# Loading the first image ahead of the constants, and normalising it before weights and tables are prepared

## The diff under test

SyncE issues image 0 first, then the matrices and the vectors, which count on a new semaphore `mats`; the rest of the constants follow in the order of before. TensorE, ScalarE and VectorE wait for `mats` (and image 0, and GpSimd's clears) and do the first norm; their part of the preparation stands behind it, with the waits that it had, and the constants' count is two transfers lower. TensorE also waits for the end of the norm before its four products, which use the norm's banks of PSUM. SyncE copies stacks 0 and 1 of image 0 after the norm, and waits for the end of the preparation before stack 2, which overwrites constants in `DU`. In VectorE's stream the class is defined ahead of the preparation instead of behind it; its methods are the same. The diff, without those moved lines:

```diff
@@ def image_steps(eng):
-    begin_with = eng.begin
-    begin_with(0)
-    first_norm(eng, 0, 0)
     step(eng, 0, 0, search=False, stream=False, older=False, fin=False)
...
@@ SyncE
-        for dst, src in ((m_all[:], mats), (v_all[:], vecs), (fc1s[:], fc1), (gates[:], gate),
+        sp.dma_start(X[0][:], x[0]).then_inc(x_loaded[0], 16)
+        sp.dma_start(m_all[:], mats).then_inc(S["mats"], 16)
+        sp.dma_start(v_all[:], vecs).then_inc(S["mats"], 16)
+        for dst, src in ((fc1s[:], fc1), (gates[:], gate),
                          (winxs, winx), (convws[:, 0:2], convw[:, 0:2]), (b1s[:], b1)):
             sp.dma_start(dst, src).then_inc(S["consts"], 16)
...
-        sp.dma_start(X[0][:], x[0]).then_inc(x_loaded[0], 16)
         sp.wait_ge(S["border_zero"], 5)
...
-        image_steps(Sync())
+        mover = Sync()
+        mover.begin(0)
+        mover.stack(0, 0, 0)
+        mover.stack(0, 0, 1)
+        sp.wait_ge(S["prep_vec"], 7)
+        sp.wait_ge(S["prep_mm"], 4)
+        sp.wait_ge(S["tables_done"], 12)
+        sp.wait_ge(S["bits_made"], ROUNDS + 2)
+        sp.wait_ge(S["b2_parts"], 6)
+        mover.stack(0, 0, 2)
+        image_steps(mover)
@@ ScalarE
-        act.wait_ge(S["consts"], 16 * 19)
-        nc.scalar.activation(a_exp, V["A_log"], ACT.Exp).then_inc(S["prep_exp"], 1)
-        act.wait_ge(S["prep_done"], 4)
+        act.wait_ge(S["mats"], 32)
         act.wait_ge(S["border_zero"], 5)
...
-        image_steps(Scalar())
+        scalar = Scalar()
+        scalar.begin(0)
+        first_norm(scalar, 0, 0)
+        nc.scalar.activation(a_exp, V["A_log"], ACT.Exp).then_inc(S["prep_exp"], 1)
+        act.wait_ge(S["prep_done"], 4)
+        act.wait_ge(S["consts"], 16 * 17)
+        image_steps(scalar)
@@ VectorE
-        dve.wait_ge(S["consts"], 16 * 19)
+        dve.wait_ge(S["mats"], 32)
+        dve.wait_ge(S["border_zero"], 5)
...
+        vector = Vector()
+        vector.begin(0)
+        first_norm(vector, 0, 0)
+
+        dve.wait_ge(S["consts"], 16 * 17)
         dve.wait_ge(S["ints"], 8)
         for dx in range(3):
...
-        image_steps(Vector())
+        image_steps(vector)
@@ TensorE
-        pe.wait_ge(S["consts"], 16 * 19)
-        pe.wait_ge(S["prep_vec"], 7)
...
+        pe.wait_ge(S["mats"], 32)
...
-        image_steps(Tensor())
+        tensor = Tensor()
+        tensor.begin(0)
+        first_norm(tensor, 0, 0)
+
+        pe.wait_ge(S["consts"], 16 * 17)
+        pe.wait_ge(S["prep_vec"], 7)
+        pe.wait_ge(S["xn"], 2 * TH)
+        pe.wait_ge(S["ln1"], TH)
...
+        pe.wait_ge(S["weights"], 32)
+        image_steps(tensor)
```

More of the change, by code:

```diff
@@ L1302, in whole @@
     OT = [sb(f"OT{i}", [128, 3 * 128]) for i in range(2)]
-    names = ("consts ints prep_exp prep_vec prep_mm prep_done border_zero b2_parts tables_done bits_made weights "
+    names = ("mats consts ints prep_exp prep_vec prep_mm prep_done border_zero b2_parts tables_done bits_made weights "
              "cen1_pe sq1 var1_pe ln1 rstd1 xn xs conv_pe u z_pe zs "
@@ L1716, in _ @@
-        dve.wait_ge(S["prep_vec"], 7)
-        dve.wait_ge(S["prep_done"], 4)
+        dve.wait_ge(S["mats"], 32)
         dve.wait_ge(S["border_zero"], 5)
@@ L1985, in weigh @@
                                 ALU.mult).then_inc(S["bank6_clear"], 1)
-        image_steps(Vector())
+        vector = Vector()
+        vector.begin(0)
+        first_norm(vector, 0, 0)
+        dve.wait_ge(S["consts"], 16 * 17)
+        dve.wait_ge(S["ints"], 8)
+        for dx in range(3):
+            v.tensor_tensor(wconv[:, :, dx, :], winxs, convws[:, :, dx, :], ALU.mult).then_inc(S["prep_vec"], 1)
+        v.tensor_scalar(skipped[:], M["CEN32"], V["Dp"], None, ALU.mult).then_inc(S["prep_vec"], 1)
@@ new lines, in _ @@
+        v.tensor_scalar(projw, M["PROJ"], V["norm_w"], None, ALU.mult).then_inc(S["prep_vec"], 1)
+        v.tensor_scalar(fc2_neg, V["fc2_b"], -1.0, None, ALU.mult).then_inc(S["prep_vec"], 1)
+        dve.wait_ge(S["prep_exp"], 1)
+        v.tensor_scalar(a_neg, a_exp, -1.0, None, ALU.mult).then_inc(S["prep_vec"], 1)
+        dve.wait_ge(S["prep_mm"], 4)
+        v.tensor_copy(wdelta[:], psum[:, 0, 0:128]).then_inc(S["prep_done"], 1)
+        v.tensor_copy(projc[:], psum[:, 2, 0:128]).then_inc(S["prep_done"], 1)
@@ new lines, in _ @@
+        v.tensor_tensor(proj_c, psum[:, 4, 0:1], V["proj_b"], ALU.add).then_inc(S["prep_done"], 1)
+        v.tensor_copy(gatec[:], psum[:, 6, 0:E]).then_inc(S["prep_done"], 1)
+        nd = S["tables_done"]
+        v.tensor_copy(nval[:], token).then_inc(nd, 1)
+        v.tensor_scalar(less, ints[0:SP_].rearrange("p i e -> p (i e)"), 0, None, ALU.is_lt).then_inc(nd, 1)
+        dve.wait_ge(nd, 2)
+        v.tensor_scalar(ints, ints, E - 1, None, ALU.bitwise_and).then_inc(nd, 1)
+        dve.wait_ge(nd, 3)
@@ new lines, in _ @@
+        v.tensor_scalar(sums[:], ints[0:SP_].rearrange("p i e -> p (i e)"), 0, None, ALU.is_equal).then_inc(nd, 1)
+        dve.wait_ge(nd, 4)
+        v.tensor_tensor(before_it[:], sums[:], less, ALU.mult).then_inc(nd, 1)
+        v.tensor_scalar(pairs, pairs, 31, None, ALU.bitwise_and).then_inc(nd, 1)
+        dve.wait_ge(nd, 6)
+        v.tensor_scalar(pick[:], pairs[0:80], 0, None, ALU.is_equal).then_inc(nd, 1)
+        v.tensor_copy(at_q, iota_q[:]).then_inc(nd, 1)
+        v.tensor_copy(at_r, iota_r[:]).then_inc(nd, 1)
@@ new lines, in _ @@
+        v.tensor_copy(later[:], order).then_inc(nd, 1)
+        v.tensor_copy(own[:, 0:1], place).then_inc(nd, 1)
+        v.tensor_scalar(own[:, 1:2], place, float(SPARE - 1), None, ALU.add).then_inc(nd, 1)
+        for r in range(ROUNDS + 1):
+            v.tensor_scalar(bits[:, r], fours, float(2 ** (BITS - 2 - 2 * r)) if r < ROUNDS else 0.0,
+                            float(shifted_eight(r - 1)) if r else 0.0, ALU.mult, ALU.add).then_inc(S["bits_made"], 1)
+        v.memset(cnt[:, 3:11], CAP).then_inc(S["bits_made"], 1)
@@ new lines, in _ @@
+        dve.wait_ge(S["bits_made"], ROUNDS + 2)
+        v.tensor_copy(b2p[:], b2s).then_inc(S["b2_parts"], 1)
+        dve.wait_ge(S["b2_parts"], 1)
+        v.tensor_tensor(b2t, b2s, b2p[:], ALU.subtract).then_inc(S["b2_parts"], 1)
+        dve.wait_ge(S["b2_parts"], 2)
+        v.tensor_copy(b2p[32:64, :], b2t[32:64, :]).then_inc(S["b2_parts"], 1)
+        v.tensor_copy(b2p[64:80, :], b2t[64:80, :]).then_inc(S["b2_parts"], 1)
+        dve.wait_ge(S["b2_parts"], 4)
+        v.tensor_tensor(b2s[64:80, :], b2t[64:80, :], b2p[64:80, :], ALU.subtract).then_inc(S["b2_parts"], 1)
@@ L1989, in _ @@
+        dve.wait_ge(S["b2_parts"], 5)
+        v.tensor_copy(b2p[64:80, :], b2s[64:80, :]).then_inc(S["b2_parts"], 1)
+        dve.wait_ge(nd, 12)
+        dve.wait_ge(S["b2_parts"], 6)
+        dve.wait_ge(S["prep_vec"], 7)
+        dve.wait_ge(S["prep_done"], 4)
+        dve.wait_ge(S["border_zero"], 5)
+        image_steps(vector)
     @block.tensor
@@ L2234, in flip @@
                 last.then_inc(S["bank6_pe"], 1)
-        image_steps(Tensor())
+        tensor = Tensor()
[5 more added lines that the diff above has]
+        pe.wait_ge(S["ln1"], TH)
+        mm(psum[:, 0, 0:128], M["WXT"][0:32], M["WDTT"][0:32], start=True, stop=True).then_inc(S["prep_mm"], 1)
+        mm(psum[:, 2, 0:128], M["CEN128"], projw, start=True, stop=True).then_inc(S["prep_mm"], 1)
+        mm(psum[:, 4, 0:1], M["PROJ"], V["norm_b"], start=True, stop=True).then_inc(S["prep_mm"], 1)
+        mm(psum[:, 6, 0:E], M["CEN128"], gates[:], start=True, stop=True).then_inc(S["prep_mm"], 1)
+        pe.wait_ge(S["prep_done"], 4)
+        pe.wait_ge(S["border_zero"], 5)
+        pe.wait_ge(S["tables_done"], 7)
+        pe.wait_ge(S["b2_parts"], 6)
+        pe.wait_ge(S["weights"], 32)
+        image_steps(tensor)
 def kernel(**inputs):
```

## What the kernel has to compute

```python
def _ln_c(v, eps=1e-06):                 # norm over the channels of a pixel
    m = jnp.mean(v, axis=1, keepdims=True)
    s = jnp.var(v, axis=1, keepdims=True)
    return (v - m) / jnp.sqrt(s + eps)

# block 1, for every image
xs = layernorm(_ln_c(x) as tokens, norm_w, norm_b)
z  = mean(xs over the tokens);  se = sigmoid(relu(z @ fc1_w + fc1_b) @ fc2_w + fc2_b)
outs = [ss2d(quarter k of the channels of xs, k, ...) for k in range(4)]
       # product, 3x3 convolution per channel, silu, a scan over the 2304 pixels, norm, gate, product
xm = concatenate(outs) * skip_scale * xs * se
x  = x + layernorm(xm, norm_w, norm_b) @ proj_w + proj_b
# block 2, for every image: 16 experts; each takes its 288 best tokens, two products with a gelu
# between them, weighted and added to the token's row
```

## Where the time went without the edit

| what | value |
|---|---|
| timed runs, median of 3 | 2634.8 us (2620.71 to 2643.83) |
| profiled execution, its own time | 2596.3 us |
| its span, first to last instruction | 2594.5 us |
| mean granted clock of TensorE | 0.891 |
| busy: TensorE, VectorE, ScalarE, GpSimd | 76%, 68%, 61%, 61% of the span |
| start of the first matmul of the norm of image 0 | 23.18 us |
| start of the first matmul of the convolution of image 0 | 58.41 us |

### One profiled run, no edit

The page is one execution under the profiler, slowest core; times in us unless marked ns, Lnnn a source line. Parts: engine busy times, 40 slices in busy tenths (PEclk is TensorE's granted clock), DMA queues, the critical chain, the costliest instruction groups (busy, mean ns, idle before and its releaser), DMA issues.

```text
span 2594.5 us, 42471 instructions
## 1 busy us (share of the span) xinstructions
PE 1981.0 (76%) x12104; PEld 1172.4 (45%) x12104; DVE 1768.4 (68%) x4446; ACT 1588.1 (61%) x3118; POOL 1573.4 (61%) x1169
## 2 busy tenths in 40 slices
PE   3776978888888888888888888788888888856442
PEld 1333444454545445444545444444445454544331
DVE  2469696868778696958787786958687877755000
ACT  2444476766767576766767676767667776644321
POOL 0000266766666676756676667767676766676863
PEclk8998799999989899989999899999999998965555
DMA  3131335454444545453554445454535544434332
GB/s 105 40 94 35 84 70 113 92 120 94 92 95 95 123 99 127 97 126 79 100 124 82 107 97 126 101 123 93 132 81 109 119 88 96 86 71 88 51 67 52
DMA packets 275590, 244.90 MB, mean 94 GB/s; under 512 B 46240, under 2 KB 245264, under 8 KB 273040
## 3 DMA queue, kind: packets, MB, share of 16 engines
q0 software_dynamic: 101376, 80.29, 22.6%
q1 hardware_dynamic: 173968, 161.69, 21.2%
HBM read 83.71 MB, written 99.16 MB: 70 GB/s over the span
## 4 chain that ended last, share of the span: by engine, by line
PE 38%; DVE 24%; issue 12%; ACT 9%; DMA 7%; SPq 6%; POOL 4%; DVEq 0%; POOLq 0%; ACTq 0%
PE psum L1996 10%; PE psum L2021 7%; DVE hots L1872 5%; SPq L1359 4%; PE psum L2214 3%; PE psum L2065 3%; DVE XS L1790 3%; POOL acc_dram L1463 2%; ACT XT L1650 2%; PE psum L2030 2%; PE psum L2066 2%; DVE U L1799 2%; PE psum L2225 2%; DMA acc_dram<-Y,IDA 2%; PE psum L2208 1%
## 5 line engine op out<-in xcount | busy, mean ns | idle before, releaser
L1463 POOL DMA_INDIRECT acc_dram<-Y,IDA x512 | 860.7, 1681 | 451.7 <-issue 162.6
L1444 POOL DMA_INDIRECT G<-rows_dram,IDX x512 | 540.0, 1055 | 458.5 <-issue 434.9
L1872 DVE TENSOR_SCALAR_CACHE_REDUCE hots<-A,cand 96x384 f32<-96x384 f32 x720 | 401.5, 605 | 33.9 <-ACT A L1585 27.2
L1983 DVE TENSOR_TENSOR Y<-psum,GT 128x256 f32<-128x256 f32 x256 | 107.8, 421 | 235.0 <-PE psum L2225 194.8
L1996 PE MATMUL psum<-U,m_all 128*128 128x384 f32 x576 | 237.0, 541 | 32.9 <-DVE U L1804 21.4
L1996 PE MATMUL psum<-SQ,m_all 128*128 128x384 f32 x576 | 226.9, 520 | 23.4 <-ACT SQ L1502 9.9
L2214 PE MATMUL psum<-XG,w1s 128*128 128x256 f32 x512 | 186.6, 449 | 56.5 <-DVE hots L1938 24.5
L1637 ACT ACTIVATE PH<-psum,b1s 128x288 f32<-128x288 f32 x256 | 127.0, 496 | 146.5 <-PE psum L2215 144.7
L2021 PE MATMUL psum<-stack,wconv 96*32 96x384 f32 x1536 | 178.3, 587 | 21.5 <-DMA stack<-XS 21.3
L2208 PE MATMUL psum<-m_all,G 128*128 128x128 f32 x512 | 115.1, 309 | 97.7 <-DMA G<-rows_dram,IDX 56.9
L2225 PE MATMUL psum<-w2s,PH 128*128 128x128 f32 x1024 | 180.2, 305 | 0.0
(11 more groups left out here) (205 smaller groups left out, 4755.1 us busy)
## 6 DMA issues: line engine op xcount, KB each, us to landing
stack<-XS SPq DMA_DIRECT2D x384, 100.0 KB
rows_dram<-XT SPq DMA_DIRECT2D x16, 1296.0 KB
X<-in_x SPq DMA_DIRECT2D x16, 1152.0 KB, 10.4
acc_dram<-XT SPq DMA_DIRECT2D x16, 1152.0 KB, 6.3
FT<-acc_dram SPq DMA_DIRECT2D x96, 192.0 KB
out<-OT SPq DMA_DIRECT2D x96, 192.0 KB
DH<-XS SPq DMA_DIRECT2D x96, 100.0 KB
DU<-XS SPq DMA_DIRECT2D x96, 100.0 KB
```

The source lines that it names most:

```text
L1444: nc.gpsimd.indirect_dma_start(G[e % NG][:, c, :], None, rows_dram[of], bass.IndirectOffsetOnAxis(IDX[of][:, col:col + 1], 0)).then_inc(ga ...
L1463: nc.gpsimd.indirect_dma_start(acc_dram, bass.IndirectOffsetOnAxis(IDA[of][:, col:col + 1], 0), Y[e % NY][:, c, :], None, compute_op=ALU.a ...
L1872: last = v.tensor_scalar((GT1, EQ1, P1)[i], A[:], cand[:, i + 1:i + 2].bitcast(F32), 0.0, ALU.is_ge, ALU.add, accum_out=cnt[:, i:i + 1])
L1983: v.tensor_tensor(Y[e % NY][:], bank6[:, 0:2 * C].rearrange("p (c n) -> p c n", c=2), GT[:, e % NH, :].unsqueeze(2).to_broadcast([FULL, 2, ...
```

## Expected

The start was read as a single file of waits, 23.2 us before the norm, ahead of a long image pipeline led by TensorE. Norm start from 23.18 to 8.2 takes 15.0 off 2634.8, giving 2619.8 us, range 2602 to 2637.

## On the chip

Run time went down by 0.7%.

The changed kernel takes 2604.2 us (median of 15 runs), the kernel before in the same series 2619.85 us (15 runs). The ratio is 0.993 with a 95% interval from 0.9902 to 0.9957: 18 us less, between 11 and 26. One run of the 15, of 2737 us at a granted clock of 0.74, is in the slow state and is left out of the ratio. A second series gave 0.9939 (0.9906 to 0.9972). The forecast was 15.0 us off, from 2634.8 to 2619.8, inside 1%. So the length that was to go went; the level was 15.6 us too high, and 15.0 of them are the base: the median of three runs from which the forecast was taken lay that much above the median of 15, 2619.85. And 15 runs tell 0.7% from nothing, where the prediction said that 1% was needed.

What follows compares the result with a forecast made beforehand.

Steps and rivals of the forecast that it cites:

- The loads: Kernel start: image 0, matrices and vectors, issued first, land at 8.1 us; norm's first matmul at 8.2 instead of 23.18.
- The preparation behind the norm: After the norm: the stack copies hide the moved preparation with 1.0 us to spare before the first convolution.
- The rival of a late preparation: After the norm: preparation half again as long ends last, 2.9 us come back, 2622.7 us; chance 0.08.
- The end of the start: Start of image 0: first convolution taken as its end, near 43.4 us in place of 58.41.
- The table load: ScalarE after the norm: its 1.28 us table load slides later but still stands 5 us before the first convolution.
- The norm itself: First norm: same steps and durations; pace of its first eight matmuls could gain or lose 2.4 us.
- The sum: Whole kernel: norm's start moves from 23.18 to 8.2, 15.0 us off, nothing given back.
- The base: Whole kernel: the 15.0 us are taken off the timed runs' median of 2634.8, giving 2619.8 us.
- tells some 1% from no change: Whole kernel: a measurement resolves about 1%, so most of the forecast 0.57% gain lies below what can be told.
- faster by over 1%: Whole kernel: measured time under 2608.4 us, reached only by the spread of the runs; chance 0.12.
- The price of the clock: Image loop: a mean clock fall of 0.02 costs 1.1 us an image, using TensorE's 38% of the chain.
- The rival itself: Image loop: TensorE's clock falls; at 0.02 the gain is gone, at 0.04 2650 us; slower has chance 0.05.

Runs made afterwards that it cites:

- e5_two_queues: Changed kernel with 12 of SyncE's 36 stack copies of image 0 issued by ScalarE, its exponential ahead of the norm, table load behind; 2601.6 us, ratio 0.9935 to the kernel before.
- e6_long_prep: Changed kernel with eight chained copies of 768 columns added to VectorE's preparation, 4.7 us; single run, no time given, first convolution 3.2 us late.
- e1_table_early: Changed kernel with ScalarE's table load for image 0 ahead of its wait for the preparation; ratios to the kernel before 0.9995 and, in another series, 0.9945.
- e4_60_late: Changed kernel with 66 chained copies on ScalarE ahead of its part of the norm, planned as about 60 us; 2656.7 us, ratio 1.017 to the kernel before.

## Looking back

### Why the prediction was right and wrong, point by point

- **The loads.** Forecast landing 8.1 and start 8.2; measured 8.27 and 8.31. The stream of like transfers in the earlier trace rows was the right thing to count on. By the figure of 358 GB/s in the Trainium skill, DMA: Bandwidth & Descriptors, section Bandwidth, the start would come an estimated 1.0 us behind the 8.2 (5.7 less 4.7 for the 2.04 MB; the 0.7 of the prediction is a slip). That section has the 358 for each of two cores that stream together and more for one alone; in the changed kernel, on one core, the stream moved 410 GB/s in its fullest window, and the measured start lies with the windows:

```profile
4.00:6.00 2.00, 0.00 (x0) 0.00 (x0) 0.00 (x0) 0.00 (x0) 1.95 (x9) 1.00 0.98 410
```

- **The preparation behind the norm.** Forecast: hidden, 1.0 us to spare ahead of the first convolution. Hidden it was, with 1.4 us by the same count (ready at 41.56 + 0.35, 43.28). What it hides behind was wrongly named: not the first stack but SyncE's 36 issues, as e5_two_queues and e6_long_prep show. The rival of a late preparation, priced at 2.9 us, would have cost nothing at the pace of e6_long_prep, and an estimated 2.4 us (2.9 less the 0.52 to spare) at the pace of the changed kernel's profile.
- **The end of the start.** The prediction followed the chain to the first convolution and stopped. The chain went on through SyncE to the convolution of third 2, at 74.78 before. That the sum is the same is luck: both happened to move alike (15.1 and 14.9 us).
- **The table load.** "Still stands 5 us before the first convolution" is wrong: it stands behind the wait for that convolution and costs U 1.3 us. It fell into slack, as e1_table_early shows, and that slack is thin: 0.52 us of idleness in one profile of the changed kernel, none in the other.
- **The norm itself.** From the first matmul to the stacks it took 25.67 us, 26.02 before, and from 25.1 to 27.2 in the other profiles (e4_60_late, where it is held up, aside). The 2.4 us on either side were a fair bound. The Trainium skill, TensorE: Matmul & The Clock Gate, Part 1, says that the gate's periods run freely; the first eight matmuls took 5.18, 4.82, 5.46 and 4.94 us in four kernels with other starts, and 4.46 in a second profile of the changed kernel, which agrees and doesn't prove it.
- **The sum.** 15.0 us off; 14.9 at the convolution of third 2 in the traces, 15.6 between the medians, 18.3 by the ratio of the first series and 16.0 by that of the second. The spans of the two profiled executions differ by only 9.6, but at a clock that is 0.005 lower in the changed kernel; at equal clock the runs give about 15 (last section). The mechanism, the norm taken out from behind the constants and the preparation, and its size were right. That it goes whole into the end was argued; e4_60_late shows it for 55.7 us.
- **The base.** This is the step that failed: "so I take the 15.0 off the median". The median was that of three runs, 2634.8, used as if it were the kernel's time; over 15 runs the same kernel has 2619.85, 15.0 lower. So the forecast of 2619.8 is the time of the kernel before, as if nothing were gained, and 15.0 of the 15.6 us by which it missed are this term. With it failed the step that a measurement "tells some 1% from no change", so that the gain would lie below what can be told. No row gives the 1%; the spread of the three single runs is of that size (14 below and 9 above their median, not "9 below and 14 above"). The ratio of two sets of 15 runs has an interval from 0.9902 to 0.9957 and tells 0.7% from nothing. The chances rested on both steps: the measured time lies under the 2608.4 that was set for faster by over 1%, which had 0.12, but only by the base; by the ratio the gain is inside the 1%, which had 0.85.
- **The price of the clock.** "1.1 us an image" for a fall of 0.02 took TensorE's share of the whole chain. The section on the hardware has it at 2.9. The rival itself didn't come about: in the second series the twelve runs of the changed kernel and the 35 of the kernel before have the same mean granted clock, 0.880.

### What to carry to other kernels

At the start of a kernel, load what the first long chain needs ahead of everything else, and let the preparation of weights run while that chain waits for something. Follow the chain to the first point where the steady pipeline takes over; here SyncE's copies, and beside them two stages on ScalarE and two products on TensorE, stood between the first convolution and it, and each loss on the way there fell into the shadow of one queue's issues, with half a microsecond or less to spare. A gain of half a per cent is better shown by the trace of the part that changed, with one large delay to show that it passes through, than by runs that scatter over one per cent; where the clock of each run is known, compare runs at equal clock.

### What the runs showed of the hardware

The same program differs by more than the change is worth, and TensorE's clock goes with it. Span and mean granted clock of two profiled executions of the changed kernel:

```profile
core 0: 2584.9 us, clock 0.886
```

```profile
core 0: 2613.2 us, clock 0.873
```

and of the second one of the kernel before (the first had 2594.5 and 0.891):

```profile
core 0: 2625.6 us, clock 0.877
```

Inside one execution, windows from one load of an image to the next, that is, of one step of the pipeline each, show where it comes from. Two neighbours in the changed kernel (columns as in the earlier trace rows):

```profile
1478.00:1618.00 140.00, 115.27 (x757) 69.28 (x758) 110.14 (x278) 99.36 (x196) 98.34 (x73) 0.98 0.50 108
1618.00:1768.00 150.00, 124.54 (x757) 71.14 (x757) 109.72 (x275) 99.12 (x195) 98.87 (x72) 0.91 0.47 101
```

and two in the kernel before:

```profile
923.90:1063.60 139.70, 115.16 (x757) 69.07 (x757) 110.11 (x275) 99.02 (x196) 98.89 (x72) 0.98 0.50 108
1063.60:1214.50 150.90, 124.49 (x756) 72.85 (x756) 110.23 (x275) 99.18 (x196) 97.08 (x72) 0.91 0.47 100
```

The count of matmuls is the same, and VectorE, ScalarE and GpSimd are busy for the same time within 2%; TensorE is busy 9.3 us longer (and its weight loads 2 to 4), and the step is 10 to 11 us longer. With the two levels of 1.2 and 2.4 GHz, 0.98 is 4% of the step at the low one, 5.6 us, and 0.91 is 18%, 27 us; the 21 us more at half pace lose 10.7 us of work, and all of it comes out in the step, not the 38% of the prediction. Over 120 such steps of ten profiled executions, a straight line through time and clock falls by 1.46 us for each 0.01 (correlation -0.91), so 2.9 us for 0.02. Steps of 139 us and of 150 us follow one another without a pattern that I found, and in both kernels alike; what makes the clock fall in one step and not in the next stays open.

Between executions it is the same. Each timed run has a mean granted clock of its own. One straight line of time over clock, with a level of its own for each of three kernels (before, changed, early table load; 125 runs), falls by 23 us for each 0.01 and leaves a spread of 3.7 us, where the runs of one kernel scatter by 8.7. At equal clock the changed kernel lies 15 us and the one with the early table load 17 us below the kernel before. The start itself enters this mean (ahead of the convolution of third 2 the clock is 0.75 in the changed kernel and 0.85 before), so the two figures are good to some 5 us.
